# 16 gate passes instead of 24 in an mLSTM phase, constants made inside that phase, and unused matmuls at its start

## The diff under test

The constants stage is gone: its memsets and identities are made at the head of GpSimd's queue in `phase1`, its two small loads stand fifth and sixth in the queue of loads, and its Tanh stands first on ScalarE. The gate weights' high and low parts now share one stationary tile of 128 columns: the gates' high parts in columns 0 to 63, the low parts in 64 to 127. So each of the 8 chunks takes two passes (moving high part, moving low part) instead of three, and the low weights' product comes out in the upper 64 partitions of the bank. ScalarE copies these with the bias (`gate_lows`), and VectorE adds them to the lower ones, once for the forget and once for the input gates. In the prologue VectorE's and ScalarE's orders differ: the gate rows of sequence 0 come before the subtractions of the key and value weights, one of which follows later, and the second layer norm comes last. Feed-forward weight loads wait for both subtractions, as before. TensorE runs 26 unused products of the identity ahead of the first transposes and 4 after them.

```diff
@@ -106,40 +106,6 @@
...
-def constants(core):
-    nc, t = core.nc, core.t
-    with ExitStack() as ph:
-        raw = core.sb(ph, "gate_raw", [P, 4], F32)
-        loaded, made, zeroed = core.sem("gate_loaded"), core.sem("const_made"), core.sem("const_zeroed")
-        block = ph.enter_context(nc.Block())
-        @block.sync
-        def _(sp):
-            sp.dma_start(raw[:, 0:2], t["g_xattn"].rearrange("(a n) -> a n", a=1).to_broadcast([P, 2])).then_inc(loaded, 16)
-            sp.dma_start(raw[:, 2:4], t["g_ffn"].rearrange("(a n) -> a n", a=1).to_broadcast([P, 2])).then_inc(loaded, 16)
-        @block.gpsimd
-        def _(pool):
-            pool.memset(core.ident[:], 0.0).then_inc(zeroed, 1)
-            pool.memset(core.ident_bf[:], 0.0).then_inc(zeroed, 1)
-            pool.memset(core.ones[:], 1.0)
-            pool.memset(core.neg_half[:], -0.5)
-            pool.wait_ge(zeroed, 2)
-            for m in (core.ident, core.ident_bf):
-                pool.affine_select(out=m[:], in_=m[:], compare_op=ALU.not_equal, fill=1.0,
-                                   base=0, pattern=[[-1, P]], channel_multiplier=1).then_inc(made, 1)
-        @block.scalar
-        def _(act):
-            act.wait_ge(loaded, 32)
-            act.activation(core.gate[:], raw[:], ACT.Tanh).then_inc(made, 1)
 NH, DH = 16, 32
...
@@ -158,11 +124,11 @@
...
         w = {
-            "wg_hi": core.wg[:, 0], "wg_lo": core.wg[:, 1],
+            "wg": core.wg[:, 0],
...
             "wkv_lo": core.pool32_r[:, 2 * EC:4 * EC, :].rearrange("p (g c) n -> p g c n", g=2),
-            "b_i": sb("b_i", [P, 1]), "b_f": sb("b_f", [P, 1]),
+            "b_g": sb("b_g", [P, 1]),
             "w_qk": sb("w_qk", [HD, 1]), "ln_g": core.ln_g,
...
@@ -170,6 +136,8 @@
...
         xln = sb("xln", [P, TPB, E])
+        gate_raw = sb("gate_raw", [P, 4])
+        g_low = nc.alloc_sbuf_tensor_at("gate_low", [P, S], F32, offset=core.wg_at + 2 * EC * P * 4)
         stats, mv = sb("stats", [P, TPB, 6]), sb("mv", [P, TPB, 2])
...
@@ -245,7 +213,7 @@
...
                  "h_ln h_ln2 w_abs_d w_first w_ld0 w_ld1 w_ld2 w_st0 w_st1 w_abs_a w_tsum w_tot w_stat w_inv w_rnd w_clip w_int ctx_in1 wg_in wkv_in b_in norm_w_in zeroed made padded w_hi w_lo w_vec CV_mm h_ev x_sh v_sum "
-                 "h_scaled h_sq h_var h_root h_out fence pool_fence sp_fence").split()
+                 "h_scaled h_sq h_var h_root h_out c_zeroed c_made gate_in gate_ok g_lows fence pool_fence sp_fence").split()
         s = {n: core.sem("p1_" + n) for n in names}
...
@@ -298,8 +266,11 @@
...
             load_ctx(0)
-            sp.dma_start(w["b_i"][0:NH, :], t["L0_xattn_bi"].rearrange("(n a) -> n a", a=1)).then_inc(s["b_in"], 16)
-            sp.dma_start(w["b_f"][32:32 + NH, :], t["L0_xattn_bf"].rearrange("(n a) -> n a", a=1)).then_inc(s["b_in"], 16)
+            sp.dma_start(gate_raw[:, 0:2], t["g_xattn"].rearrange("(a n) -> a n", a=1).to_broadcast([P, 2])).then_inc(s["gate_in"], 16)
+            sp.dma_start(gate_raw[:, 2:4], t["g_ffn"].rearrange("(a n) -> a n", a=1).to_broadcast([P, 2])).then_inc(s["gate_in"], 16)
+            sp.wait_ge(s["zeroed"], 1)
+            sp.dma_start(w["b_g"][0:NH, :], t["L0_xattn_bi"].rearrange("(n a) -> n a", a=1)).then_inc(s["b_in"], 16)
+            sp.dma_start(w["b_g"][32:32 + NH, :], t["L0_xattn_bf"].rearrange("(n a) -> n a", a=1)).then_inc(s["b_in"], 16)
             for g, name in enumerate(("L1_xattn_Wk", "L1_xattn_Wv")):
...
@@ -336,6 +307,7 @@
...
                     sp.wait_ge(s["gates"], B)
+                    sp.wait_ge(s["i_used"], B)
                     for i in range(2):
...
@@ -393,7 +365,9 @@
...
                 dve.wait_ge(s["gates"], b + 1)
-                gc.link(dve.tensor_scalar(f_pre[:], psR[p][32:32 + NH, 0:S], w["b_f"][32:32 + NH, :], None, ALU.add))
+                dve.wait_ge(s["g_lows"], b + 1)
+                gc.link(dve.tensor_tensor(f_pre[:], psR[p][32:32 + NH, 0:S], g_low[32:32 + NH, :], ALU.add))
+                dve.tensor_tensor(i_pre[:], psR[p][0:NH, 0:S], g_low[0:NH, :], ALU.add).then_inc(s["i_used"], 1)
                 dve.scalar_tensor_tensor(out=l_abs[:], in0=f_pre[:], scalar=-1.0, in1=f_pre[:], op0=ALU.mult,
...
@@ -548,16 +522,17 @@
...
                 dve.wait_ge(s["w_hi"], 1)
-                dve.tensor_tensor(w["wg_lo"][:], wg_pad, w["wg_hi"][:].bitcast(F32), ALU.subtract).then_inc(s["w_lo"], 1)
-            def kv_weights():
-                for g in range(2):
-                    dve.wait_ge(s["w_hi"], 2 + g)
-                    dve.tensor_tensor(w["wkv_lo"][:, g], wkv_in[:, g], w["wkv_hi"][:, g].bitcast(F32), ALU.subtract
-                                      ).then_inc(s["w_lo"], 1)
+                dve.tensor_tensor(w["wg"][:, :, P // 2:], wg_pad[:, :, 0:P // 2], w["wg"][:, :, 0:P // 2].bitcast(F32), ALU.subtract
+                                  ).then_inc(s["w_lo"], 1)
+            def kv_weights(g):
+                dve.wait_ge(s["w_hi"], 2 + g)
+                dve.tensor_tensor(w["wkv_lo"][:, g], wkv_in[:, g], w["wkv_hi"][:, g].bitcast(F32), ALU.subtract
+                                  ).then_inc(s["w_lo"], 1)
...
                 dve.wait_ge(s["norm_w_in"], 48)
+                dve.wait_ge(s["gate_ok"], 1)
                 dve.tensor_tensor(w["w_qk"][:], norm_w[:, 0:1], norm_w[:, 1:2], ALU.mult).then_inc(s["w_vec"], 1)
...
@@ -570,16 +545,16 @@
...
             value_write(0, 0)
-            kv_weights()
-            dve.wait_ge(s["b_in"], 32)
             dve.wait_ge(s["zeroed"], 4)
             gate_rows(0, 0)
-            layer_norm(1)
+            kv_weights(0)
             scan_sums(0)
             scan_maxima(0)
-            x_shifts(1)
             gate_stack(0)
             gate_parts(0, 0)
+            kv_weights(1)
+            layer_norm(1)
+            x_shifts(1)
             vectors()
...
@@ -657,7 +632,16 @@
...
+            pool.memset(core.ones[:], 1.0)
+            pool.memset(core.neg_half[:], -0.5)
+            pool.memset(w["b_g"][:], 0.0)
+            pool.memset(core.ident[:], 0.0).then_inc(s["c_zeroed"], 1)
+            pool.memset(core.ident_bf[:], 0.0).then_inc(s["c_zeroed"], 1)
             pool.memset(wg_pad, 0.0).then_inc(s["zeroed"], 1)
+            pool.wait_ge(s["c_zeroed"], 2)
+            for m in (core.ident, core.ident_bf):
+                pool.affine_select(out=m[:], in_=m[:], compare_op=ALU.not_equal, fill=1.0,
+                                   base=0, pattern=[[-1, P]], channel_multiplier=1).then_inc(s["c_made"], 1)
             ln_power(0)
...
@@ -707,12 +691,13 @@
...
-            def i_copy(b, p):
+            def gate_lows(b, p):
...
                 if not (isinstance(b, int) and b == 0):
-                    act.wait_ge(s["stack_rdy"], b)
-                act.activation(i_pre[:], psR[p][0:NH, 0:S], ACT.Identity, bias=w["b_i"][0:NH, :]).then_inc(s["i_used"], 1)
+                    act.wait_ge(s["i_used"], b)
+                act.activation(g_low[0:P // 2, :], psR[p][P // 2:, 0:S], ACT.Identity, bias=w["b_g"][0:P // 2, :]
+                               ).then_inc(s["g_lows"], 1)
...
@@ -810,7 +795,7 @@
...
                     if nxt and k == 6:
-                        i_copy(n, q)
+                        gate_lows(n, q)
                     if nxt and k == 7:
...
@@ -834,19 +819,21 @@
...
+            act.wait_ge(s["gate_in"], 32)
+            act.activation(core.gate[:], gate_raw[:], ACT.Tanh).then_inc(s["gate_ok"], 1)
             act.preload_act_table_set("natural_log_exp_and_others")
...
             act.wait_ge(s["padded"], 2)
-            act.activation(w["wg_hi"][:], wg_pad, ACT.Copy).then_inc(s["w_hi"], 1)
+            act.activation(w["wg"][:, :, 0:P // 2], wg_pad[:, :, 0:P // 2], ACT.Copy).then_inc(s["w_hi"], 1)
             for f in range(4):
...
             act.wait_ge(s["wkv_in"], 32)
-            for g in range(2):
-                act.activation(w["wkv_hi"][:, g], wkv_in[:, g], ACT.Copy).then_inc(s["w_hi"], 1)
+            act.activation(w["wkv_hi"][:, 0], wkv_in[:, 0], ACT.Copy).then_inc(s["w_hi"], 1)
             act.wait_ge(s["b_in"], 32)
-            i_copy(0, 0)
+            gate_lows(0, 0)
             gate_log(0)
+            act.activation(w["wkv_hi"][:, 1], wkv_in[:, 1], ACT.Copy).then_inc(s["w_hi"], 1)
             kv_copy(0, 0, 0)
...
@@ -889,7 +876,7 @@
...
-            GATE_PASSES, KV_PASSES = 3 * 2 * EC, 3 * EC
+            GATE_PASSES, KV_PASSES = 2 * 2 * EC, 3 * EC
...
@@ -898,9 +885,10 @@
...
                     pe.wait_ge(s["lo"], 4 * b + 4)
-                pairs = [((w["wg_hi"][:, c, :], w["wg_lo"][:, c, :]), (xT_hi[:, p, c, :], xT_lo[:, p, c, :])) for c in range(EC)]
-                pairs += [((w["wg_hi"][:, EC + c, :], w["wg_lo"][:, EC + c, :]), (cT_hi[:, p, c, :], cT_lo[:, p, c, :])) for c in range(EC)]
-                mm = three(psR[p][:, 0:S], pairs, first, end)
+                passes = [(w["wg"][:, c, :], a[:, p, c, :]) for c in range(EC) for a in (xT_hi, xT_lo)]
```

(18 more changed lines are left out.)

## The program it belongs to

```python
def _mlstm_forward(q, k, v, Wi, bi, Wf, bf, ln_scale):
    ...
    x = jnp.concatenate([q, k, v], axis=-1)
    ig = (x @ Wi + bi).transpose(0, 2, 1)[..., None]
    fg = (x @ Wf + bf).transpose(0, 2, 1)[..., None]
    ...
    log_f = jax.nn.log_sigmoid(fg)
    log_f_cum = jnp.concatenate([jnp.zeros((b, nh, 1, 1), q.dtype), jnp.cumsum(log_f, axis=2)], axis=2)
    ...
    log_D = log_fg + jnp.transpose(ig, (0, 1, 3, 2))
    max_log_D = jnp.max(log_D, axis=-1, keepdims=True)
    D = jnp.exp(log_D - max_log_D)
    qk = jnp.einsum('bhsd,bhtd->bhst', qh, kh) / jnp.sqrt(jnp.asarray(dh, q.dtype))
    C = qk * D
    normalizer = jnp.maximum(jnp.abs(C.sum(-1, keepdims=True)), jnp.exp(-max_log_D))
    ...
    h = jnp.einsum('bhst,bhtd->bhsd', Cn, vh)
```

## Baseline

| what | before |
|---|---|
| median of 3 runs | 1245.92 us (1240.39 to 1246.14) |
| the profiled execution: time, span | 1243.93 us, 1242.2 us |
| TensorE busy over the span | 1179.8 us (95%) |
| VectorE, ScalarE, GpSimd busy | 905.9, 761.1, 620.1 us |
| TensorE busy, 100 to 200 us | 98.41 of 100 us |
| TensorE busy, 0 to 40 us | 18.1 of 40 us |
| granted TensorE clock: 0 to 25, 25 to 30, 30 to 40, 40 to 330 us | 1.00, 0.65, 0.84, 1.00 of full |

### Profiler output for the unedited kernel

The page is one execution under the profiler, slowest core; times in us unless marked ns, Lnnn a source line. Parts: engine busy times, 40 slices in busy tenths (PEclk is TensorE's granted clock), DMA queues, the critical chain, the costliest instruction groups (busy, mean ns, idle before and its releaser), DMA issues.

```text
span 1242.2 us, 21965 instructions
## 1 busy us (share of the span) xinstructions
PE 1179.8 (95%) x7135; PEld 940.6 (76%) x7153; DVE 905.9 (73%) x1826; ACT 761.1 (61%) x1769; POOL 620.1 (50%) x612
## 2 busy tenths in 40 slices
PE   3899999999958999989999999999999999999997
PEld 3788888888823444458888888888888888888886
DVE  5679888888378999889866776676667666766753
ACT  4687777775358988877655554554555445545541
POOL 4223788878478787453433433343344344433431
PEclk9999999999979999999999999999999999999999
DMA  6466254443294775543010011011100100101000
GB/s 186 169 232 209 85 189 144 154 136 111 69 194 107 226 224 133 136 110 128 30 47 22 27 38 30 23 32 38 38 23 24 46 21 25 38 30 38 1 18 17
DMA packets 117704, 110.21 MB, mean 89 GB/s; under 512 B 67456, under 2 KB 82304, under 8 KB 117376
## 3 DMA queue, kind: packets, MB, share of 16 engines
q1 hardware_dynamic: 117632, 109.30, 29.8%
HBM read 70.48 MB, written 24.12 MB: 76 GB/s over the span
## 4 chain that ended last, share of the span: by engine, by line
PE 53%; ACT 7%; DVE 7%; issue 3%; SPq 1%; POOL 1%; DMA 1%; ACTq 0%; DVEq 0%; POOLq 0%
PE bank L2203 45%; PE bank L2248 4%; ACT f_h L1430 2%; DVE f_h L1205 2%; PE bank L2229 2%; DVE f_hmax L1211 1%; ACT planes L1435 1%; ACT f_sil L1418 1%; ACT f_sil L1424 1%; SPq L1125 1%; ACT pr L2098 1%; ACT f_y L1404 1%; DVE f_stats L1181 1%; PE bank L2286 1%; PE bank L2212 1%
## 5 line engine op out<-in xcount | busy, mean ns | idle before, releaser
L2098 ACT ACTIVATE pr<-bank,s_nbias,q_scale 128x256 f32<-128x256 f32 x256 | 141.2, 561 | 133.0 <-DVE s_nbias L1810 132.3
L1998 POOL TENSOR_TENSOR pr<-pr,p_rden 128x512 f32<-128x512 f32 x64 | 99.0, 1547 | 191.2 <-DVE p_rden L1814 191.2
L1987 POOL TENSOR_TENSOR q_sq<-q_raw 128x512 f32<-128x512 f32 x64 | 68.2, 1066 | 151.0 <-ACT q_raw L2086 151.0
L1822 DVE TENSOR_TENSOR pT_lo<-bank,pT_hi 128x512 fp32r<-128x512 f32 x128 | 82.5, 686 | 62.4 <-ACT pT_hi L2107 62.3
L440 DVE SCALAR_TENSOR_TENSOR D<-bank,D 128x384 f32<-128x384 f32 x128 | 70.2, 553 | 62.4 <-PE bank L963 53.7
L2203 PE MATMUL bank<-wo_hi,oT_hi 128*128 128x512 f32 x256 | 103.4, 404 | 0.0
L2203 PE MATMUL bank<-pool_r,a_xT_hi 128*128 128x512 f32 x256 | 100.9, 394 | 0.0
L2203 PE MATMUL bank<-wo_hi,oT_lo 128*128 128x512 f32 x256 | 100.2, 391 | 0.0
L2086 ACT ACTIVATE q_raw<-bank 128x512 f32<-128x512 f32 x64 | 38.3, 598 | 100.9 <-PE bank L2203 100.4
L2203 PE MATMUL bank<-wo_lo,oT_hi 128*128 128x512 f32 x256 | 99.8, 390 | 0.0
L1994 POOL TENSOR_TENSOR q_scale<-q_me,neg_half 128x4 f32<-128x4 f32 x64 | 65.0, 1015 | 68.4 <-DVE q_me L1793 68.4
(11 more groups left out here) (304 smaller groups left out, 3728.7 us busy)
## 6 DMA issues: line engine op xcount, KB each, us to landing
w_stage<-in_L_ffn_w SPq DMA_DIRECT2D x48, 512.0 KB, 3.9
w_int_scratch<-w_stage_int SPq DMA_DIRECT2D x24, 256.0 KB, 2.4
x_res<-in_x SPq DMA_DIRECT2D x8, 512.0 KB, 6.3
ctx_in<-in_ctx SPq DMA_DIRECT2D x8, 512.0 KB, 5.9
kT_scratch<-kT_out SPq DMA_DIRECT2D x8, 512.0 KB, 3.5
v_scratch<-v_out SPq DMA_DIRECT2D x8, 512.0 KB, 4.7
planes<-in_L_ffn_pweight SPq DMA_DIRECT2D x16, 256.0 KB, 3.2
planes<-in_L_ffn_nweight SPq DMA_DIRECT2D x16, 256.0 KB, 3.7
```

Source lines behind the costliest of these rows:

```text
L1822: dve.tensor_tensor(pT_lo[:, j, :], psP[j][:], pT_hi[:, j, :].bitcast(F32), ALU.subtract).then_inc(s["p_lo"], 1)
L1987: pool.tensor_tensor(q_sq[:], q_raw[:], q_raw[:], ALU.mult).then_inc(s["q_sq"], 1)
L1998: pool.tensor_tensor(pr[:, GH // 2:], pr[:, GH // 2:], rden[:, GH // 2:].unsqueeze(2).to_broadcast([P, GH // 2, S]), ALU.mult).then_inc(s[ ...
L2098: last = act.activation(pr[:, h, :], psS[h // 2][:, (h % 2) * S:(h % 2 + 1) * S], ACT.Exp, bias=nbias[:, h:h + 1], scale=q_scale[:, p, h:h ...
```

## Forecast, written ahead of the run

TensorE was taken to bound the mLSTM phase. The start's 4.0 us and the windows' 4.9 us sum to 8.9 us saved from 1245.9, so 1237.0 us, range 1231.5 to 1241.5 us.

## On the chip

Slower: a run takes 2.8% more time than it did.

The changed kernel takes 1277.51 us (median, 1274.43 to 1288.32) against 1245.03 us before. The ratio over the single runs is 1.0284, with a 95% interval of 1.0216 to 1.0351. It is slower by 32 us where 9 us were forecast to be saved, outside the forecast range of 1231.5 to 1241.5 us. The profiled execution has a span of 1277.6 us, and its mean granted clock is 0.946 of full where it was 0.990.

The account below looks back on a forecast made before the run.

Parts of the forecast that it names:

- TensorE bounds the mLSTM phase: From about 40 us TensorE is busy almost without gaps, so time saved there reaches the end of the kernel.
- Eight passes less at 0.12 us each: In seven windows, eight of 24 gate passes go: 0.94 us per window, about 0.7 us remaining, 4.9 us saved.
- The two passes that were to be lost in a longer wait: Two removed passes per window stood ahead of the 0.52 us wait for the context's low part and only lengthen it.
- The start gains 4.0 us at VectorE's first window multiplication: Prologue: earlier normalised rows and VectorE's new order start that multiplication near 35.8 us instead of 39.77, 4.0 us saved.
- The unused matmuls sit in idle time and only keep the clock up.: Unused products at the kernel's start fall in idle time and only keep the clock up; no time counted for them.
- The strongest way to a slower kernel: Feed-forward weight loads issued 4.5 us later, VectorE stalls of 0.9 us per window, start's gain lost: about 1252 us.

## Looking back

### Why the prediction was wrong

**The main cause.** The change leaves out eight of the 24 gate passes in each of seven windows. TensorE then had less work in steps 3 to 5, and the granted clock fell from 2.4 to 1.2 GHz within the mLSTM phase and stayed there for tens of microseconds. In the profiled execution of the changed kernel it was at half from 160.4 us for 23.9 us and from 208.2 us for 85.3 us; before, it was full from 40 to 340 us. With eight unused products per window in the place of the removed ones, and all else as changed, the clock was full from 45 to 335 us and the kernel took 1239.37 us against 1277.51 us. With the eight passes left out of the kernel before, and the other 16 shared out over the same three steps, it took 1275 to 1339 us. Both directions show that the missing passes bring the falls and the loss; how they do it is shown only in part, as told below.

**"TensorE bounds the mLSTM phase."** Right: the phase ended later by what TensorE lost, and the first transposes of the feed-forward stage moved from 349.35 to 388.43 us. What followed took no longer: 892.9 us from there to the end before, 889.2 us after.

**Eight passes less at 0.12 us each, of which 0.7 us per window remains, times seven: 4.9 us saved.** This is the step that failed. It priced the passes at the full clock and took the clock of the kernel before for granted, although removing work is what can change it. At full clock the price was even low. From one wait for the context's low part to the next, the first two windows took 36.5 and 37.4 us (48.29, 84.81, 122.25 us), where they had taken 37.5 and 38.2 us (52.04, 89.49, 127.72 us): 0.9 and 0.8 us saved. The two passes that were to be lost in a longer wait weren't: the wait stayed at 0.52 us. Seven such windows would have given about 6 us. Against them stand two half-clock stretches: 490 matmuls in 108.7 us where the full clock did 8.2 per us, so about 49 us lost. The first of those waits came 3.75 us earlier than before, which is what the start had gained by then. 49 less 6 and less 3.75 is 39 us, and the phase ended 39 us late.

**The start gains 4.0 us at VectorE's first window multiplication.** The number was near, in part by luck: it moved from 39.77 to 35.13 us, 4.6 us. The normalisation started at 10.84 us instead of 11.53 us, since ScalarE waited for the scalars of the Tanh until 9.32 us and then loaded a table for 1.28 us, as forecast. But the forecast put the unused products at nothing, and they are in the 4.6 us. Without them the multiplication started at 37.28 us, 2.5 us earlier than before, and the gate passes of sequence 0 took until 22.46 us instead of 20.34 us. So about 2.1 us came from the faster clock up to the end of those passes and 2.5 us from the rest, in one profiled execution each. Not all of the gain lasted. With eight unused products back in steps 3 to 5 of each window the multiplication started at 35.88 us, but the clock was at half from 36.1 to 42.9 us, the first wait for the context's low part came only 1.8 us earlier than before, and the feed-forward stage began 2.1 us earlier (347.27 instead of 349.35 us). That kernel was 4.4 us faster in the time, so about half of its gain came behind the mLSTM phase, and what made that half isn't known.

**"The unused matmuls sit in idle time and only keep the clock up."** They do more than keep it: in the kernel before the gate passes of sequence 0 were 0.21 us apart, with the unused products 0.12 us. For the time of the whole kernel they are harmless and no gain can be told: without them the changed kernel took 1283.41 us, within the spread of 1274.43 to 1288.32 us with them. They act in the first 20 us, and the clock fell at 160 us.

**The strongest way to a slower kernel** was named as late feed-forward weight loads and an added stall of VectorE in each window, 1252 us. That isn't what happened. Up to the first fall the windows ran faster than before, so loads and stalls cost nothing there. The forecast had the direction of that risk but not its mechanism, and gave slower a chance of 0.03.

**Busy time didn't show it.** In the 113 us ahead of the first fall TensorE was busy 111.00 us in the changed kernel; in the same stretch before it was busy 111.09 us. The Trainium skill, TensorE: Matmul & The Clock Gate, section "A second HAM failure mode: psum-queue depth-cycling", tells of a kernel in which short idle times between groups of matmuls, when frequent, make the clock go back and forth between its two levels. The trace agrees in part: the longest idle time in the window ahead of the fall at 160.4 us was 0.52 us. But the kernel before had the same wait and kept its clock, once even 3.5 us behind a wait of 0.82 us (275 to 279 us), so here such waits alone don't do it.

**What stays open.** Two kinds of fall were seen. One is in the gate stretch, within 1.7 us after the wait for the context's low part; both falls of the changed kernel are of this kind. The other goes with a wait of 0.7 to 2.2 us for VectorE, and it alone appears in the profiled executions with four passes back. Without the unused products at the start, and in the kernel before with the eight passes left out, both kinds appear, two and two, three and two. Neither the kernel before nor the one with all eight back in place shows a wait of the second kind. With the eight passes in another step of the window the kernel took 1262.87 us, and its execution showed one fall of each kind and two such waits of 0.71 us, so shorter windows aren't the whole reason for them. Over all profiled executions seven such waits lasted 2.0 to 2.2 us, and the clock fell with every one, in its last 0.3 us or within 2.6 us after it; of the shorter ones, of 0.7 to 0.8 us, some passed without a fall. Each of the seven stands behind a clip on VectorE that took 2.88 to 2.89 us instead of 0.69 us and had begun within 0.04 us after GpSimd's multiplication of `h_n` by `ln_g`. That the one held up the other is likely but wasn't tested, nor whether the clock would stay up with the two kept apart. Why the gate stretch is passed at full clock in one window (48, 85 and 122 us) and not in the next (159 us), and how long a half-clock stretch lasts, from 6.8 to 85.3 us, isn't settled. Whether the full gain of about 6 us in the windows can be had by other filling wasn't tried.

### What to carry to other kernels

A removed matmul may cost more than it took: price a removal not only by its duration, but allow for a fall of the granted clock, and read the clock of every stretch of the kernel after before anything else. If a gain fails to come and TensorE is fully busy with fewer matmuls per microsecond, put the removed work back as unused products; that one run tells what the missing work does from what the rest of the change does. Where a profile's clock record begins late, read the clock of the time before it from the distance of equal matmuls. Keep changes of the start and of the loop apart: here the kernel with the passes put back gained 4.4 us, and leaving them out lost 38 us.

### What the runs showed of the hardware

The clock can fall while TensorE is busy: before the fall at 160.4 us its longest idle time in that window was 0.52 us, and with the eight passes left out of the kernel before it fell at 52.6 us and stayed at half for 85.3 us, with TensorE busy for 85.10 of 85.10 us. A wholly busy TensorE at half clock thus did not get the full clock back at once. A program whose clock falls this way also spreads: the kernel before lay within 1241.13 and 1246.66 us over 13 runs, and with only the eight passes left out within 1275.37 and 1339.49 us over four.

Unused products ahead of the first real ones raised the clock that these got: the gate passes of sequence 0 were 0.12 us apart with them and 0.21 us without.

A clip on VectorE (128x1024, median 0.69 us) took 2.88 to 2.89 us in all seven cases in which it began 0.03 to 0.04 us after GpSimd's multiplication of 128x1024 elements, which took 2.37 us in them. Where the multiplication began 0.2 to 0.4 us after the clip, the clip took 0.77 to 1.00 us.
